# First node stage: residual sum from TensorE and PSUM, paired row moments

**Profiler page.** The page is one execution under the profiler, slowest core; times in us unless marked ns, Lnnn a source line. Parts: engine busy times, 40 slices in busy tenths (PEclk is TensorE's granted clock), DMA queues, the critical chain, the costliest instruction groups (busy, mean ns, idle before and its releaser), DMA issues. The chain is left out here.

```text
span 5447.6 us, 66937 instructions
## 1 busy us (share of the span) xinstructions
PE 3003.2 (55%) x13524; PEld 2062.4 (38%) x13524; DVE 2684.1 (49%) x10249; ACT 2634.7 (48%) x6571; POOL 3301.4 (61%) x2846
## 2 busy tenths in 40 slices
PE   1222221000554545599997888888699993222266
PEld 1112121000333333355553555554467773222255
DVE  3444443897333333377774333333399992110056
ACT  3655554797111111388884333333377772111178
POOL 4777777687777777311114888888422226777722
PEclk8555555555766767799998888889899996555579
DMA  7434334565333333344443343333333333333388
GB/s 267 91 84 91 84 90 79 185 225 173 64 58 60 60 59 60 81 164 164 164 163 106 87 88 88 88 88 88 73 133 132 133 119 65 60 60 62 51 266 307
DMA packets 403963, 620.54 MB, mean 114 GB/s; under 512 B 91064, under 2 KB 194684, under 8 KB 402240
## 3 DMA queue, kind: packets, MB, share of 16 engines
q1 hardware_dynamic: 216264, 365.30, 20.8%
q0 software_dynamic: 180320, 220.83, 20.3%
q10 hardware_dynamic: 7320, 33.78, 1.6%
HBM read 360.22 MB, written 259.43 MB: 114 GB/s over the span
## 5 line engine op out<-in xcount | busy, mean ns | idle before, releaser
L263 POOL DMA_INDIRECT agg<-msg_out,msg_target x392 | 703.8, 1795 | 163.8 <-issue 113.6
L239 PE MATMUL att_sums<-att_val,att_same 128*128 128x130 f32 x784 | 184.6, 429 | 750.4 <-ACT att_val L433 396.5
L239 PE MATMUL msg_p_sum<-msg_msg,msg_same 128*128 128x128 f32 x1568 | 278.3, 350 | 394.4 <-DVE msg_msg L780 394.4
L283 POOL DMA_INDIRECT msg_x_src<-x,msg_idx x392 | 386.8, 987 | 149.6 <-issue 107.6
L239 PEld LDWEIGHTS att_sums<-att_val,att_same 128*128 128x128 f32 x784 | 171.8, 332 | 762.9 <-issue 762.9
L283 POOL DMA_INDIRECT msg_x_dst<-x,msg_idx x392 | 385.2, 983 | 119.4 <-issue 111.5
L910 PE MATMUL msg_p_src<-ident,msg_u 128*128 128x128 f32 x392 | 128.8, 350 | 586.2 <-DVE msg_u L803 586.2
L997 POOL TENSOR_TENSOR gru_x<-gru_var,power 128x4 f32<-128x4 f32 x98 | 99.5, 1015 | 559.6 <-DVE gru_var L1031 559.6
L239 PE MATMUL conv_sums<-conv_val,conv_same 128*128 128x128 f32 x784 | 181.1, 425 | 465.9 <-ACT conv_val L1454 232.7
L239 PEld LDWEIGHTS msg_p_sum<-msg_msg,msg_same 128*128 128x128 f32 x1568 | 255.9, 256 | 470.7 <-issue 242.3
L263 POOL DMA_INDIRECT agg<-conv_out,conv_target x196 | 314.5, 1605 | 89.0 <-issue 67.2
(11 more groups left out here) (176 smaller groups left out, 10012.8 us busy)
## 6 DMA issues: line engine op xcount, KB each, us to landing
agg<-zero SPq DMA_DIRECT2D x98, 512.0 KB, 4.6
x<-ff_x POOLq DMA_DIRECT2D x98, 262.0 KB, 2.4
nconv_x<-x SPq DMA_DIRECT2D x98, 262.0 KB, 4.9
natt_agg<-agg SPq DMA_DIRECT2D x98, 260.0 KB, 2.8
x<-natt_x POOLq DMA_DIRECT2D x98, 260.0 KB, 2.8
gru_x<-x SPq DMA_DIRECT2D x98, 260.0 KB, 2.7
x<-gru_x SPq DMA_DIRECT2D x98, 260.0 KB, 2.1
ff_x<-x SPq DMA_DIRECT2D x98, 260.0 KB, 2.8
```

Source lines behind the costliest of these rows:

```text
L239: product = nc.tensor.matmul(sums[:, j, 0:columns], K.same[:, s, i, (j - first) * P:(j - first + 1) * P], rows[:, s, i, :], start=(i == fi ...
L263: pool.indirect_dma_start(table[:, :], bass.IndirectOffsetOnAxis(ap=K.target[:, s, j:j + 1], axis=0), out[:, s, j, :], None, compute_op=AL ...
L283: pool.indirect_dma_start(rows[:, s, j, :], None, source[:, :], bass.IndirectOffsetOnAxis(ap=K.idx[:, s, at + j:at + j + 1], axis=0)).then ...
```

**Old kernel.**

| quantity | value |
|---|---|
| median of 3 runs | 5435.97 us |
| profiled execution, its own time | 5449.3 us |
| span of its trace | 5447.6 us |
| VectorE busy, whole span | 2684.1 us (49%) |
| ScalarE busy, whole span | 2634.7 us (48%) |
| GpSimd busy, whole span | 3301.4 us (61%) |
| TensorE busy, whole span | 3003.2 us (55%) |

**Reference program.**

```python
h = relu(layernorm(x))                       # per node row
# per edge: w = exp(cos(h[row], h[col]) * beta - shift); the edge stage sums
#   agg0[row] += (w * h[col], w, 1)          # 130 columns
# node stage, with w_self for the self loop:
x1   = x + (agg_sum + w_self * h) / (agg_weight + w_self)
inv1 = 1 / sqrt(var(x1) + 1e-5);  off1 = -mean(x1) * inv1    # stored beside x1 for the next stage
isq  = 1 / sqrt(degree + 1)                                   # kept for the last layer
```

**Modification.**

`h` is no longer scaled by `w_self`. TensorE adds, in PSUM, the aggregate times the identity and `h` times a scaled identity that the setup makes. VectorE takes `x1` in one operation for each of a block's four rows: PSUM times the reciprocal of the denominator, plus `x`. The moments of `x` and `x1` are taken by `pair_stats`, which reads two rows interleaved with one `bn_stats` and uses its even and odd results as they come, so `bn_aggr`, `scale` and the copy of `isq` go. GpSimd issues the stores and computes nothing. ScalarE keeps `h` and three small square roots a block. The lags between engines are set anew.

```diff
+            act.wait_ge(w_ready, 1)
+            nc.scalar.activation(c["w_ident"][:, :], c["ident"][:, :], ACT.Copy, scale=c["w_self"][:, :])
...
+    p_num = [sc.ps(f"p_num{s}", [P, T, D]) for s in range(2)]
...
         @block.gpsimd
-                nc.gpsimd.tensor_tensor(num[:, s % 2, :, :], h[:, s % 2, :, :], agg[:, s, :, 0:D],
-                                        ALU.add).then_inc(num_ready, 1)
-                nc.gpsimd.tensor_tensor(x1[:, s, :, 0:D], mean[:, s % 2, :, :], x[:, s, :, :],
-                                        ALU.add).then_inc(sum_ready, 1)
...
         @block.vector
-                    last = nc.vector.bn_stats(stats[:, s % 2, j, :], x[:, s, j, :])
-                    last = nc.vector.bn_aggr(mom[:, s % 2, j, :], stats[:, s % 2, j, :])
-                nc.vector.tensor_scalar(scale[:, s % 2, :], inv[:, s % 2, :], c["w_self"][:, :], None,
-                                        ALU.mult).then_inc(scale_ready, 1)
-                nc.vector.tensor_scalar(isq_all[:, bass.ds(T * g, T)], isq[:, s % 2, :], 0.0, None,
-                                        ALU.add).then_inc(kept, 1)
+            def moments(g, k, s):
+                pair_stats(nc, stats[:, s % 2, :, :], x[:, s, :, :]).then_inc(stats_ready, 1)
+            def sums(g, k, s):
+                dve.wait_ge(num_made, g + 1)
+                for j in range(T):
+                    last = nc.vector.scalar_tensor_tensor(x1[:, s, j, 0:D], p_num[s % 2][:, j, :], rden[:, s, j:j + 1],
+                                                          x[:, s, j, :], ALU.mult, ALU.add)
+                last.then_inc(sum_ready, 1)
+                dve.wait_ge(sum_ready, g + 1)
+                pair_stats(nc, stats1[:, s % 2, :, :], x1[:, s, :, 0:D]).then_inc(stats1_ready, 1)
+            def step(g, k, s):
+                moments(g, k, s)
+                affine(g - 1, (s - 1) % RING)
+                affine1(g - 4, (s - 4) % RING)
+                sums(g - 3, *before(k, s, 3))
...
         @block.scalar
-                    last = nc.scalar.activation(mean[:, s % 2, j, :], num[:, s % 2, j, :], ACT.Copy,
-                                                scale=rden[:, s, j:j + 1])
+            def step(g, k, s):
+                roots(g, k, s)
+                rows(g - 1, (s - 1) % RING)
+                root1(g - 3, (s - 3) % RING)
...
+        @block.tensor
+                pe.wait_ge(agg_in[s], 16 * (k + 1))
+                if past(g, 2):
+                    pe.wait_ge(sum_ready, g - 1)
+                nc.tensor.matmul(p_num[s % 2][:, :, :], c["ident"][:, :], agg[:, s, :, 0:D], start=True, stop=False)
+                pe.wait_ge(h_ready, g + 1)
+                nc.tensor.matmul(p_num[s % 2][:, :, :], c["w_ident"][:, :], h[:, s % 2, :, :], start=False,
+                                 stop=True).then_inc(num_made, 1)
```

More of the change, by code:

```diff
@@ L130, in setup @@
     lead_ready = sc.sem("lead_ready")
+    w_ready = sc.sem("w_ready")
     with nc.Block() as block:
@@ L137, in _ @@
             act.wait_ge(lead_ready, 1)
-            nc.scalar.activation(c["w_self"][:, :], c["lead"][:, :], ACT.Exp)
+            nc.scalar.activation(c["w_self"][:, :], c["lead"][:, :], ACT.Exp).then_inc(w_ready, 1)
+            act.wait_ge(w_ready, 1)
+            nc.scalar.activation(c["w_ident"][:, :], c["ident"][:, :], ACT.Copy, scale=c["w_self"][:, :])
         @block.vector
@@ L491, in nodes_attention @@
     h = sc.sb("h", [P, 2, T, D])
-    num = sc.sb("num", [P, 2, T, D])
-    mean = sc.sb("mean", [P, 2, T, D])
     x1 = sc.sb("x1", [P, RING, T, X1])
[L495 to L499, removed]
+    stats = sc.sb("stats", [P, 2, T // 2, 6])
+    stats1 = sc.sb("stats1", [P, 2, T // 2, 6])
     std = sc.sb("std", [P, 2, T])
     std1 = sc.sb("std1", [P, 2, T])
-    sdeg = sc.sb("sdeg", [P, 2, T])
-    isq = sc.sb("isq", [P, 2, T])
+    sdeg = sc.sb("sdeg", [P, RING, T])
     inv = sc.sb("inv", [P, 2, T])
@@ L507, in nodes_attention @@
     rden = sc.sb("rden", [P, RING, T])
+    p_num = [sc.ps(f"p_num{s}", [P, T, D]) for s in range(2)]
     x_in, agg_in, x1_out = sc.sem2("x_in", RING), sc.sem2("agg_in", RING), sc.sem2("x1_out", RING)
-    stats_ready, mom_ready, scale_ready = sc.sem("stats_ready"), sc.sem("mom_ready"), sc.sem("scale_ready")
+    stats_ready, std_ready, sdeg_ready = sc.sem("stats_ready"), sc.sem("std_ready"), sc.sem("sdeg_ready")
     inv_ready, off_ready, h_ready = sc.sem("inv_ready"), sc.sem("off_ready"), sc.sem("h_ready")
[L511 to L515, removed]
+    den_ready, rden_ready, num_made = sc.sem("den_ready"), sc.sem("rden_ready"), sc.sem("num_made")
+    sum_ready, stats1_ready, std1_ready = sc.sem("sum_ready"), sc.sem("stats1_ready"), sc.sem("std1_ready")
+    inv1_ready, x1_ready = sc.sem("inv1_ready"), sc.sem("x1_ready")
     with nc.Block() as block:
@@ L521, in step @@
                     sp.wait_ge(sum_ready, g - RING + 1)
-                    sp.wait_ge(rden_ready, g - RING + 1)
-                    sp.wait_ge(sdeg_ready, g - RING + 1)
-                    sp.wait_ge(num_ready, g - RING + 1)
                     sp.sem_inc(sc.ticks, 1)
@@ L531, in _ @@
         def _(pool):
-            def store(g, s):
+            def step(g, k, s):
                 pool.wait_ge(x1_ready, g + 1)
                 pool.dma_start(block_of(x1_v, g), x1[:, s, :, :].rearrange("p t d -> p (t d)")).then_inc(x1_out[s], 16)
[L536 to L542, removed]
-                nc.gpsimd.tensor_tensor(num[:, s % 2, :, :], h[:, s % 2, :, :], agg[:, s, :, 0:D],
-                                        ALU.add).then_inc(num_ready, 1)
[L545 to L551, removed]
-                nc.gpsimd.tensor_tensor(x1[:, s, :, 0:D], mean[:, s % 2, :, :], x[:, s, :, :],
-                                        ALU.add).then_inc(sum_ready, 1)
             sweep(pool, groups, step, RING)
[L555 to L558, removed]
             for s in range(RING):
@@ L563, in _ @@
         def _(dve):
[L564 to L586, removed]
-                dve.wait_ge(x_in[s], 16 * (k + 1))
-                for j in range(T):
-                    last = nc.vector.bn_stats(stats[:, s % 2, j, :], x[:, s, j, :])
[L591 to L598, removed]
-                    last = nc.vector.bn_aggr(mom[:, s % 2, j, :], stats[:, s % 2, j, :])
-                last.then_inc(mom_ready, 1)
+            def moments(g, k, s):
+                dve.wait_ge(x_in[s], 16 * (k + 1))
+                if past(g, 2):
+                    dve.wait_ge(off_ready, g - 1)
+                pair_stats(nc, stats[:, s % 2, :, :], x[:, s, :, :]).then_inc(stats_ready, 1)
                 dve.wait_ge(agg_in[s], 16 * (k + 1))
@@ L603, in step, with affine @@
                                         ALU.add).then_inc(den_ready, 1)
[L604 to L611, removed]
+            def affine(g, s):
@@ L621, in step @@
-                dve.wait_ge(isq_ready, g + 1)
-                nc.vector.tensor_scalar(isq_all[:, bass.ds(T * g, T)], isq[:, s % 2, :], 0.0, None,
-                                        ALU.add).then_inc(kept, 1)
-                dve.wait_ge(scale_ready, g + 1)
-                nc.vector.scalar_tensor_tensor(off[:, s % 2, :], mom[:, s % 2, :, 0], -1.0, scale[:, s % 2, :], ALU.mult,
-                                               ALU.mult).then_inc(off_ready, 1)
-            sweep(dve, groups, step, RING)
@@ L628, in _ @@
[L628 to L633, removed]
+                nc.vector.reciprocal(inv[:, s % 2, :], std[:, s % 2, :]).then_inc(inv_ready, 1)
+                dve.wait_ge(den_ready, g + 1)
+                nc.vector.reciprocal(rden[:, s, :], den[:, s % 2, :]).then_inc(rden_ready, 1)
@@ new lines, in affine @@
+                dve.wait_ge(inv_ready, g + 1)
+                nc.vector.scalar_tensor_tensor(off[:, s % 2, :], by_row(stats[:, s % 2, :, :])[:, :, 1], -1.0,
+                                               inv[:, s % 2, :], ALU.mult, ALU.mult).then_inc(off_ready, 1)
+                dve.wait_ge(sdeg_ready, g + 1)
+                nc.vector.reciprocal(isq_all[:, bass.ds(T * g, T)], sdeg[:, s, :])
+            def sums(g, k, s):
+                dve.wait_ge(num_made, g + 1)
+                dve.wait_ge(rden_ready, g + 1)
+                if past(g, RING):
+                    dve.wait_ge(x1_out[s], 16 * k)
+                for j in range(T):
[3 more added lines that the diff above has]
+                dve.wait_ge(sum_ready, g + 1)
+                if past(g, 2):
+                    dve.wait_ge(x1_ready, g - 1)
+                pair_stats(nc, stats1[:, s % 2, :, :], x1[:, s, :, 0:D]).then_inc(stats1_ready, 1)
@@ new lines, in affine1 @@
+            def affine1(g, s):
+                dve.wait_ge(std1_ready, g + 1)
+                nc.vector.reciprocal(x1[:, s, :, D], std1[:, s % 2, :]).then_inc(inv1_ready, 1)
+                dve.wait_ge(inv1_ready, g + 1)
+                nc.vector.scalar_tensor_tensor(x1[:, s, :, D + 1], by_row(stats1[:, s % 2, :, :])[:, :, 1], -1.0,
```

(89 more changed lines are left out.)

**Predicted.** The prediction took VectorE to bound the first node stage at 3.57 us a block; work removed and added there summed to about -0.25 us a block, -24 us over 98 blocks, giving 5412 us, range 5388 to 5441.

**After the run.** New time over old: 0.9955, so close to no change.

The kernel after took 5408.14 us, the median of nine runs (5397.04 to 5414.26); the kernel before took 5428.32 us over its nine. The ratio is 0.9955, with a 95% interval of 0.9942 to 0.9969: 0.45% faster; by the two medians it is 20.2 us, 0.37%.

What follows compares the result with a forecast made beforehand.

Steps and rivals of the forecast that it cites:

- The time: Whole kernel: 5412 us, range 5388 to 5441, with -24 us from 98 blocks of the first node stage.
- VectorE sets the pace at 3.57 us a block: First node stage, steady stretch: VectorE, busy 285 of 300 us, is the limit; 84 blocks at 3.57 us each.
- VectorE's exchange saves 0.25 us a block.: First node stage: work VectorE loses against work it gains sums to about -0.25 us a block.
- The 46 us of the scale: VectorE's scaling operation in the steady stretch: 46 us that go, its 574 ns mean looking like waits for GpSimd's additions.
- the 0.1 us of the denominator: VectorE's denominator operation, 331 ns: part of its excess, 0.1 us a block, counted as a wait for GpSimd that goes.
- Paired moments and the dropped aggregations: VectorE: two sets of moments in pairs save 0.18 us a block; 656 aggregations, 60 us of the stretch, go.
- the sum out of PSUM: VectorE's four new operations reading PSUM: 1.12 us a block added.
- Waits on VectorE's own results: VectorE operations that follow one another at once: estimated 0.2 us a block added.
- The waits for GpSimd: VectorE's scale, mean 574 ns, and denominator, 331 ns, look like waits for GpSimd's additions, which go too.
- TensorE: Two new products of 512 columns take 1.85 us a block, under VectorE's 3.3; a busier TensorE should get more clock.
- The slower case: TensorE's clock stays at 0.50: 3.85 us a block against 3.57, 5463 us; slower by over 0.5% had chance 0.09.
- ScalarE and GpSimd: First node stage: ScalarE loses four divisions and GpSimd its additions, so neither can become the limit.

**Why the prediction's number was right and its reason was not.**

The main cause of the measured gain is that GpSimd no longer adds in this stage, so that VectorE no longer waits for GpSimd's additions. Leaving these two additions out of the old kernel, with all instructions of VectorE and ScalarE kept, gave a ratio of 0.9948 (0.9931 to 0.9964), the whole gain of the change (0.9955, 0.9942 to 0.9969); the paired moments alone gave 0.998 (0.997 to 0.999). Two additions a block that nobody reads, put beside the new kernel, took its block from 3.38 to 4.49 us. Leaving the additions out of the old kernel also shortens the way from `h` to `x1`, but VectorE, which set the pace there, was idle for only 4.7 of 260 us, so a shorter way had little to give it.

- *The time.* 5412 us were forecast and 5408.14 measured; a gain of 24 us from a median of three runs, against 20.2 from a median of nine, inside the range. That they lie so close is in part luck: all of the 24 us were to come from the pace of the blocks, and the pace gave 0.16 us a block, some 15 us over 98 blocks. The rest, by the traces, lies at the start and the end of the stage, for which the forecast had no term.
- *"VectorE sets the pace at 3.57 us a block", as work.* This step failed. VectorE was full, but not with work: its busy time of 285 in 300 us held its waits for GpSimd, as small operations on 128x4 elements lasted up to 1.2 us because an addition was running. Without the additions the same VectorE work fits under 3.32 us a block, and ScalarE, busy 255 of 260 us, is the limit. And 3.57 was a mean of unlike blocks. The old kernel loops over six blocks; between turns of this loop it stored a block every 3.35 to 3.45 us, once a turn it took 4.18, and in the first blocks some 4.9; the mean spacing of the loads in the middle is 3.53. (The 336 records that gave 3.57 are those of `x1`'s moments, the second set and not the first.)
- *"VectorE's exchange saves 0.25 us a block."* Mis-attributed. The 46 us of the scale, counted as work that goes, were mostly a wait: the operation takes 574 ns in the old kernel and 219 without the additions. With the 0.1 us of the denominator some 0.46 us of waits a block stand in the sum, and without them its terms add up to 0.2 us more work and not less. The runs show the same sign. By busy time VectorE took 3.47 us a block in the old kernel, 3.18 with the additions left out, and 3.28 in the new one: the waits gone are worth 0.29, and the exchange of its own work cost 0.10. Paired moments and the dropped aggregations are worth 1.2 us a block in the new kernel (4.60 us with the old moments, 3.38 with the new), but the sum out of PSUM takes 1.14 us of that (1.12 was forecast).
- *Waits on VectorE's own results, 0.2 us a block.* No run shows this term by itself. All idle time of VectorE in the new kernel is 7.6 of 260 us, 0.10 us a block.
- *The waits for GpSimd.* They were suspected from the mean lengths of the scale and the denominator, both small operations of VectorE, but priced as means over all blocks. At the turn of the loop one wait of the denominator cost 0.8 us, and in the first blocks two waits a block, 2 us by their records, went with blocks some 1.5 us longer. In the two traces the start and the end of the stage hold 22 of 33 us. The traced execution of the old kernel was 21 us above its median, so in other executions the slow start may be shorter; that was not traced. At the start the additions are not the only way out: the paired moments alone, with the additions kept, brought it from 67.4 to 53.4 us, where leaving out the additions brought 51.3 and the whole change 51.4.
- *TensorE.* Right: 1.85 us a block were forecast, 150.3 us over some 77 blocks is 1.95, under VectorE's 3.38. The mean granted clock was 0.57 around TensorE's first work and 1.00 after it. The slower case, a clock that stays at 0.50 and 5463 us, did not come.
- *ScalarE and GpSimd.* Right that neither becomes the limit: 179 and 42 us busy of 260.

Why did the paired moments alone bring so little? VectorE then ran ahead to 3.28 us a block, but each turn of the loop shifted it against GpSimd, and two offsets waited 2.2 us in all; the block took 4.90 us and the round of six 21.2, as before. And why not the additions alone? Without the paired moments the sum from PSUM put VectorE at 4.60 us a block and the kernel at 1.0175 of the old one. The change needed its moments to pay for its sum; its gain came from emptying GpSimd.

What stays open is how long the slow start lasts in a typical execution of the old kernel, and why it ends after about ten blocks.

**What to carry to other kernels.**

Before an engine's busy share is taken as its work, compare the mean length of its small operations with their shortest: 128x4 elements at 574 ns, with 219 ns where the other engine is idle, are a wait under another engine's instruction, and the timeline shows whose end they share. Look at the spacing of blocks one by one: a mean over a loop hides its turns and its first blocks, and a wait that fits into the pattern between turns may not fit there. A change that moves work between engines should be run by halves: here each half alone was worth little or less than nothing.

**What the runs showed of the hardware.**

- Some operations of VectorE that start under a running addition of GpSimd last until it ends, though they have only 128x4 elements: `tensor_scalar` took 1.02 us for 0.20, and `scalar_tensor_tensor` with both tensors in SBUF 1.18, 1.22 and 1.32 us for 0.16. Reciprocals ran under additions at their usual 0.14 to 0.18 us. The Trainium skill, page "SBUF — State Buffer", section "Who interferes with whom", states it as a rule: an instruction of VectorE with two SBUF inputs contends with one of GpSimd that reads SBUF, and so does one in a mode that uses both ports, as `tensor_scalar` can; whoever issues first has the ports, and the other "fully blocks". The trace agrees: the offset took 1218 ns in place of 163 beside additions that nobody read. Where an offset and an addition start within 0.01 us of each other, as in the old kernel at 1130.08 us, the offset took its usual 0.16; which of the two issued first the records do not tell. By the same section an operation with at most one SBUF input outside those modes does not contend. The reciprocals agree, and so do the sums with one tensor in PSUM and one in SBUF: at the start of the stage with the additions that nobody reads, GpSimd added from 971.32 to 982.21 us without a break, and the four sums that begin at 973.96 took 1.09 us together and those at 978.07 1.11, where four take 1.14 without additions.
- A turn of the loop cost VectorE 0.32 us in the old kernel (idle ahead of the first statistics of the round) and 0.42 with the paired moments in it. In the new kernel that is nearly all it costs: a round of six stores takes 20.3 us where six times the shortest spacing, 3.33, is 20.0. In the old one the same delay cost 0.8 us, since the denominator then fell under an addition.
- The clock of TensorE was at 0.50 (1.2 GHz) while it had no work, and at 1.00 (2.4 GHz) in the new stage with 1.95 us of products in 3.38; where the block took 4.49 or 4.60 us, the mean granted clock of the same stretch was 0.78 and 0.77. TensorE was not the limit in any of them.
